# Final norm with tokens on partitions, products of ones at TensorE's beginning, weights centred in two parts, one patch sum put later

**Trace summary.** The page is one execution under the profiler, slowest core; times in us unless marked ns, Lnnn a source line. Parts: engine busy times, 40 slices in busy tenths (PEclk is TensorE's granted clock), DMA queues, the critical chain, the costliest instruction groups (busy, mean ns, idle before and its releaser), DMA issues.

```text
span 313.4 us, 9694 instructions
## 1 busy us (share of the span) xinstructions
PE 268.1 (86%) x4381; PEld 204.9 (65%) x4381; DVE 204.7 (65%) x405; ACT 91.8 (29%) x223; POOL 32.5 (10%) x29
## 2 busy tenths in 40 slices
PE   0999999999798999949888997976899997569865
PEld 0566677778696977738776764756787664435443
DVE  3257869987848567436678488465765461596991
ACT  1023301320000036545225433464324532321210
POOL 1971100210392000000000000000000000000000
PEclk9999999999999999997969999996976999779979
DMA  7999700000000000000003006000000000000001
GB/s 297 421 422 423 316 1 0 2 0 0 0 2 0 2 1 3 0 4 2 2 4 114 22 0 254 33 4 2 1 4 2 0 0 0 1 2 0 0 0 42
DMA packets 2729, 18.70 MB, mean 60 GB/s; under 512 B 464, under 2 KB 784, under 8 KB 1936
## 3 DMA queue, kind: packets, MB, share of 16 engines
q1 hardware_dynamic: 2704, 18.34, 14.7%
HBM read 18.01 MB, written 0.33 MB: 59 GB/s over the span
## 4 chain that ended last, share of the span: by engine, by line
PE 68%; DVE 22%; issue 4%; ACT 3%; DMA 1%; DVEq 0%; ACTq 0%
PE ps L1186 13%; PE ps L1496 7%; PE ps L1733 4%; PE ps L1230 4%; PE ps L1585 3%; PE ps L1594 3%; PE ps L1477 3%; PE ps L1244 3%; PE ps L1696 2%; PE ps L1616 2%; PE ps L1176 2%; PE ps L1645 2%; PE ps L1662 2%; PE ps L1759 1%; DVE big L988 1%
## 5 line engine op out<-in xcount | busy, mean ns | idle before, releaser
L1186 PE MATMUL ps<-big,cwb 128*128 128x384 f32 x120 | 42.6, 508 | 8.1 <-DVE cwb L667 8.1
L1186 PEld LDWEIGHTS ps<-big,cwb 128*128 128x128 f32 x120 | 23.4, 198 | 22.9 <-DVE cwb L667 8.1
L1496 PE MATMUL ps<-xT,wl 128*128 128x320 f32 x88 | 24.5, 434 | 1.3 <-DVE xT L1085 0.9
L1496 PEld LDWEIGHTS ps<-xT,wl 128*128 128x128 f32 x88 | 16.6, 190 | 8.4 <-ACT wguT L351 1.7
L284 POOL TENSOR_TENSOR xs<-xs,big 128x640 f32<-128x640 f32 x14 | 21.5, 1538 | 1.4
L1585 PE MATMUL ps<-wt,big 32*32 32x32 f32 x1280 | 15.7, 203 | 6.3 <-DVE wt L991 2.8
L1585 PEld LDWEIGHTS ps<-wt,big 32*32 32x32 f32 x1280 | 13.8, 114 | 8.8 <-DVE wt L991 3.9
L1034 DVE COPY_PREDICATED wt<-cst,ps 128x320 f32<-128x320 int32 x16 | 8.0, 502 | 17.0 <-PE ps L1594 17.0
L327 ACT COPY pecT<-ps 128x384 f32<-128x384 f32 x12 | 5.7, 479 | 43.4 <-PE ps L1186 43.4
L1594 PE MATMUL ps<-wt,big 32*32 32x32 f32 x1280 | 14.5, 203 | 4.4 <-issue 4.4
L1244 PE MATMUL ps<-wt,pecT 128*128 128x256 f32 x72 | 16.6, 381 | 1.4 <-DVE big L763 1.4
(11 more groups left out here) (284 smaller groups left out, 511.7 us busy)
## 6 DMA issues: line engine op xcount, KB each, us to landing
big<-in_patches SPq DMA_DIRECT2D x6, 960.0 KB, 11.4
wl<-in_layers SPq DMA_DIRECT2D x2, 2176.0 KB, 19.4
wf<-in_ffn SPq DMA_DIRECT2D x1, 2112.0 KB, 16.9
wl<-in_layers SPq DMA_DIRECT2D x2, 1040.0 KB, 15.4
wt<-in_tok SPq DMA_DIRECT2D x1, 1536.0 KB, 23.7
wt<-in_tok SPq DMA_DIRECT2D x1, 768.0 KB, 8.6
cwb<-in_conv SPq DMA_DIRECT2D x1, 640.0 KB, 4.1
cst<-in_constants SPq DMA_DIRECT2D x1, 320.0 KB, 24.0
```

Source lines behind the costliest of these rows:

```text
L1186: last = mm(ps[:, i % 4, 0:GRP], cwc[:, k, c * P:(c + 1) * P], xg[:, g, k, :], start=(k == 0), stop=(k == KC - 1))
L1496: last = mm(ps[:, bank, 0:NT], w(c, j), x[:, c, :], start=(c == 0), stop=(c == CH - 1))
```

**Starting point.**

| what | us |
| --- | --- |
| median of three runs (315.80 to 319.44) | 316.66 |
| the profiled execution, its own time | 315.18 |
| its span in the trace | 313.4 |
| TensorE busy | 268.1 |
| VectorE busy | 204.7 |
| ScalarE busy | 91.8 |
| GpSimd busy | 32.5 |
| VectorE busy in the 10 us from 50 to 60 us | 9.48 |
| TensorE busy in the 6 us from 262 to 268 us | 2.33 |

**Task.**

```python
def layernorm(x): return (x - mean(x)) / sqrt(var(x) + 1e-5)          # over the last axis
def rmsnorm(x, w): return x * rsqrt(mean(x * x) + 1e-6) * w

# 64 images -> 36 patches of 14 x 14 x 3 each -> 4 windows of 9 patches + 1 class token, 256 channels
pe = conv(pixels, conv_w, stride=14)
red = mean of each window's 9 patches
q = ln(red) @ wq;  k, v = split(ln(win) @ wkv)                          # 8 heads of 32
local = red + softmax(q k / 16) v @ proj_w + proj_b                     # each window over its 9 patches
cls = class_emb + (attention of the class query over the 4 windows) @ ga_proj_w + b
h = concat(local @ mod_w + mod_b, cls)                                  # 64 x 5 tokens

x = layernorm(h)
for l in range(2):
    x = x + delta_attention(rmsnorm(x, n1[l])) @ Wo[l]                  # recurrent delta rule along the batch of 64
    g, y = split(rmsnorm(x, n2[l]) @ Wg[l]);  x = x + silu(g) * y @ Wd[l]
h = h + rmsnorm(x, final_norm_w)

n = fp4(layernorm(h))                                                   # blocks of 16, weights rounded the same way
h = h + fp4(silu(n @ fp4(gate).T) * (n @ fp4(up).T)) @ fp4(down).T
```

**Change tried.** The final norm no longer works on `xT` in place. TensorE multiplies `xT`, with tokens as rows of the result, by a diagonal matrix `fwd` of the norm's weights, and sums the squares with tokens on partitions; ScalarE makes one root for each token; VectorE scales the products out of PSUM and adds the old sum in one operation, group by group, with the statistics behind each. The old sum (`hT0 + m0`) is finished in layer 0, transposed at the start of layer 1 in place of one of four filling products (`keep_clock`) and copied to `h1` there. At the beginning TensorE multiplies 32 x 64 pieces of ones 35 times before its first convolution, the convolution weights are centred in two parts (two and three of five slices), and the last of GpSimd's patch sums waits for the second softmax.

```diff
         rs3 = sb("rs3", [P, 3])
+        rsf = sb("rsf", [P, 3])
+        fwd = sb("fwd", [P, CH, P])
         xqT = pf[:, 3 * C:3 * C + CH * NT].rearrange("p (c n) -> p c n", c=CH)
...
                     old = xg[:, g, :, 0:P] if first else xs[:, hf]
+                    if g == 5 and a == 2:
+                        pool.wait_ge(S["attn"], 2)
                     if not first:
...
+                if l:
+                    act_.wait_ge(S["h1_t"], 1)
+                    act_.wait_ge(S["zeros"], 1)
+                    nc.scalar.copy(h1[:, 0:2, :], ps[:, 7, :].rearrange("p (t n) -> p t n", t=2)).then_inc(S["h1"], 1)
+                    nc.scalar.copy(h1[0:64, 2, :], ps[0:64, 6, 0:C]).then_inc(S["h1"], 1)
                 silu_kq(0)
...
                                      ).then_inc(S["silu"], 1)
+                if l == 0:
+                    for c in range(CH):
+                        nc.scalar.activation(fwd[:, c, :], ident, ACT.Copy, scale=vec[:, V_FW + c:V_FW + c + 1]
+                                             ).then_inc(S["h1"], 1)
                 y_out(4, 0)
...
-            act_.wait_ge(S["x"], EACH["x"] * LAYERS + 2)
-            nc.scalar.activation(sqx[:, :, :], xT[:, :, :], ACT.Square).then_inc(S["fin_sq"], 1)
+            for c in range(CH):
+                act_.wait_ge(S["x"], EACH["x"] * LAYERS + 1 + c)
+                nc.scalar.activation(sqx[:, c, :], xT[:, c, :], ACT.Square).then_inc(S["fin_sq"], 1)
             act_.wait_ge(S["fin_ms"], 1)
-            rsqrt(act_, rs[:, :], ps[:, 0, 0:NT], "fin_rs", EPS_RMS, k=1)
-
-            act_.wait_ge(S["h1_t"], 1)
-            act_.wait_ge(S["zeros"], 1)
-            nc.scalar.copy(h1[:, 0:2, :], ps[:, 1, :].rearrange("p (t n) -> p t n", t=2)).then_inc(S["h1"], 1)
-            nc.scalar.copy(h1[0:64, 2, :], ps[0:64, 2, 0:C]).then_inc(S["h1"], 1)
+            rsqrt(act_, rsf[:, 0:2], ps[:, 0:2, 0], "fin_rs", EPS_RMS, k=1)
+            act_.wait_ge(S["fin_ms"], 2)
+            rsqrt(act_, rsf[0:64, 2:3], ps[0:64, 2, 0:1], "fin_rs", EPS_RMS, k=3)
+            act_.wait_ge(S["stats"], 2)
+            rsqrt(act_, rs3[:, 0:1], mv[:, 0, 1:2], "rs3", EPS_LN, k=1)
             act_.wait_ge(S["stats"], 6)
-            rsqrt(act_, rs3[:, :], mv[:, :, 1], "rs3", EPS_LN, k=1)
+            rsqrt(act_, rs3[:, 1:3], mv[:, 1:3, 1], "rs3", EPS_LN, k=3)
             weights_out(6, 9)
...
             dve.wait_ge(S["cw"], 16)
-            v.tensor_reduce(cmean[:, :], cw[:, :, :], AX.X, ALU.add).then_inc(S["cwc"], 1)
-            dve.wait_ge(S["cwc"], 1)
-            v.tensor_scalar(cmean[:, :], cmean[:, :], 1.0 / C, None, ALU.mult).then_inc(S["cwc"], 1)
-            dve.wait_ge(S["cwc"], 2)
-            v.tensor_tensor(cwc[:, :, :], cw[:, :, :], cmean[:, :].unsqueeze(2).broadcast_to([KP, KC, C]),
-                            ALU.subtract).then_inc(S["cwc"], 1)
+
+            def centred(at, end, done):
+
+                k = slice(at, end)
+                v.tensor_reduce(cmean[:, k], cw[:, k, :], AX.X, ALU.add).then_inc(S["cwc"], 1)
+                dve.wait_ge(S["cwc"], done + 1)
+                v.tensor_scalar(cmean[:, k], cmean[:, k], 1.0 / C, None, ALU.mult).then_inc(S["cwc"], 1)
+                dve.wait_ge(S["cwc"], done + 2)
+                v.tensor_tensor(cwc[:, k, :], cw[:, k, :], cmean[:, k].unsqueeze(2).broadcast_to([KP, end - at, C]),
+                                ALU.subtract).then_inc(S["cwc"], 1)
+
+            centred(0, 2, 0)
+            centred(2, KC, 3)
             v.tensor_scalar(cmean9[:, :], cmean[:, :], 1.0 / NP_, None, ALU.mult).then_inc(S["cwc"], 1)
...
                 step(v.tensor_copy(ttc[:, :, :], ic.unsqueeze(1).broadcast_to([P, NG, 32])))
+                if l == 0:
+                    dve.wait_ge(S["m0"], 2)
+                    v.tensor_tensor(hT0[:, :, :], hT0[:, :, :], m0[:, :].unsqueeze(1).broadcast_to([P, CH, NT]), ALU.add
+                                    ).then_inc(S["h0"], 1)
                 dve.wait_ge(S["ss_mm"], EACH["ss_mm"] * l + 1)
...
                     weights(3, 3)
-                else:
-                    v.tensor_tensor(hT0[:, :, :], hT0[:, :, :], m0[:, :].unsqueeze(1).broadcast_to([P, CH, NT]), ALU.add
-                                    ).then_inc(S["h0"], 1)
...
-            dve.wait_ge(S["fin_rs"], 2)
-            dve.wait_ge(S["x"], EACH["x"] * LAYERS + 2)
-            for c in range(CH):
-                v.scalar_tensor_tensor(xT[:, c, :], xT[:, c, :], vec[:, V_FW + c:V_FW + c + 1], rs[:, :], ALU.mult,
-                                       ALU.mult).then_inc(S["fin_y"], 1)
-            dve.wait_ge(S["fin_y"], 2)
-            dve.wait_ge(S["h0"], 1)
-            v.tensor_tensor(hT0[:, :, :], hT0[:, :, :], xT[:, :, :], ALU.add).then_inc(S["fin_y"], 1)
-
-            dve.wait_ge(S["h1"], 2)
-            for p in range(3):
+            def final_norm(p):
+
+                n = P if p < 2 else 64
+                src = ps[0:n, 3, p * C:(p + 1) * C] if p < 2 else ps[0:n, 4, 0:C]
+                dve.wait_ge(S["fin_rs"], 2 if p < 2 else 4)
+                v.scalar_tensor_tensor(h1[0:n, p, :], src, rsf[0:n, p:p + 1], h1[0:n, p, :], ALU.mult, ALU.add
+                                       ).then_inc(S["fin_y"], 1)
+                dve.wait_ge(S["fin_y"], p + 1)
                 v.bn_stats(stt[:, p, :], h1[:, p, :]).then_inc(S["stats"], 1)
-            for p in range(3):
-                dve.wait_ge(S["stats"], p + 1)
+                dve.wait_ge(S["stats"], 2 * p + 1)
                 v.bn_aggr(mv[:, p, :], stt[:, p, :]).then_inc(S["stats"], 1)
-            dve.wait_ge(S["rs3"], 2)
-            dve.wait_ge(S["stats"], 6)
-            for p in range(3):
+
+            def centred_rows(p):
+
+                dve.wait_ge(S["stats"], 2 * p + 2)
+                dve.wait_ge(S["rs3"], 2 if p == 0 else 4)
                 v.tensor_scalar(xn[:, p, :], h1[:, p, :], mv[:, p, 0:1], rs3[:, p:p + 1], ALU.subtract, ALU.mult
                                 ).then_inc(S["xn"], 1)
+
+            dve.wait_ge(S["h1"], 4)
+            dve.wait_ge(S["h1_t"], 2)
+            for p in range(2):
+                final_norm(p)
+            centred_rows(0)
+            final_norm(2)
+            dve.wait_ge(S["xn"], 1)
+            quantize(xn[:, 0, :], "xq")
+            centred_rows(1)
+            centred_rows(2)
             dve.wait_ge(S["xn"], 3)
-            quantize(xn[:, 0, :], "xq")
             quantize(xn[:, 1:3, :].rearrange("p t n -> p (t n)"), "xq")
...
                 for k in range(KC):
+                    if i == 0 and k == 2:
+                        pe.wait_ge(S["cwc"], 6)
                     last = mm(ps[:, i % 4, 0:GRP], cwc[:, k, c * P:(c + 1) * P], xg[:, g, k, :],
...
                 pe.wait_ge(S["xsum"], 8 * hf + 8)
-                pe.wait_ge(S["cwc"], 4)
+                pe.wait_ge(S["cwc"], 7)
                 if hf:
...
+            pe.wait_ge(S["ones"], 1)
+            for _ in range(35):
+                mm(ps[0:32, 7, 0:64], ones[:, 0:32], ones[:, 0:64], start=True, stop=True)
             pe.wait_ge(S["cwc"], 3)
...
                     norm(l, 0)
-                    keep_clock(7, 4)
+                    pe.wait_ge(S["h0"], 1)
+                    for p in range(3):
+                        n = P if p < 2 else 64
+                        for c in range(CH):
+                            o_ = ps[:, 7, C * p + c * P:C * p + (c + 1) * P] if p < 2 else ps[0:64, 6, c * P:(c + 1) * P]
+                            last = nc.tensor.transpose(o_, hT0[:, c, P * p:P * p + n], ident)
+                    last.then_inc(S["h1_t"], 1)
+                    keep_clock(5, 3)
                     pe.wait_ge(S["h"], EACH["h"] * l)
...
-            pe.wait_ge(S["fin_sq"], 1)
-            norm_sum(ps[:, 0, 0:NT], sqx[:, :, :], ones[:, :]).then_inc(S["fin_ms"], 1)
-            pe.wait_ge(S["fin_y"], 3)
-            for p in range(3):
-                n = P if p < 2 else 64
-                for c in range(CH):
-                    o_ = ps[:, 1, C * p + c * P:C * p + (c + 1) * P] if p < 2 else ps[0:64, 2, c * P:(c + 1) * P]
-                    last = nc.tensor.transpose(o_, hT0[:, c, P * p:P * p + n], ident)
-            last.then_inc(S["h1_t"], 1)
+            pe.wait_ge(S["h1"], 2)
+            for c in range(CH):
+                pe.wait_ge(S["x"], EACH["x"] * LAYERS + 1 + c)
+                for p in range(3):
+                    n = P if p < 2 else 64
+                    o_ = ps[:, 3, C * p + c * P:C * p + (c + 1) * P] if p < 2 else ps[0:64, 4, c * P:(c + 1) * P]
+                    last = mm(o_, xT[:, c, P * p:P * p + n], fwd[:, c, :], start=True, stop=True)
+                pe.wait_ge(S["fin_sq"], c + 1)
+                if c:
+                    last.then_inc(S["h1_t"], 1)
+                for p in range(3):
+                    n = P if p < 2 else 64
+                    last = mm(ps[0:n, p, 0:1], sqx[:, c, P * p:P * p + n], ones[:, 0:1], start=(c == 0), stop=(c == CH - 1))
```

(5 more changed lines are left out.)

**Forecast.** TensorE was taken to bound the first 70 us, then alternate with VectorE and ScalarE behind the last residual. 5.0 + 2.3 + 0.8 - 0.3 = 7.8 us, rounded down for the clock, gave 309.2 us, range 306.2 to 312.2.

**Effect.** Run time went down by 2.9%.

The changed kernel takes 306.71 us (median; 304.40 to 308.96) where the kernel before took 316.81 in the same session. The ratio is 0.971 with a 95% interval of 0.9634 to 0.9787, about 9.2 us of the time before. Executions of the changed kernel differ by 4.6 us among themselves, and their spans go with TensorE's mean granted clock: 302.6 us at 0.954, 307.2 at 0.933. Ratios leave disturbed executions out, medians do not, so a ratio is what to compare by.

A forecast was written before the change was run, and what follows sets the result against it.

The forecast's parts named there:

- the norm: Last residual addition to quantisation: transposes and copies moved to layer 1, products before the root; quantisation at about 269.0, 5.0 us back.
- the beginning: Start to the end of the second convolution: ending at about 13.8 us instead of 16.8, 2.3 of these 3.0 counted.
- the softmax: Second half's softmax step, 1.61 us beside GpSimd's last patch sum against 0.23 in the first; moving that sum saves 0.8.
- 0.3 in layer 1: Filling products ahead of layer 1: growing from 2.15 us to about 2.5 with six transposes and three fillers, 0.3 lost.
- slow start: First 20 convolution products: 2.0 us lost at low speed, which products of ones should spend while the weights load.
- The split: Convolution weights centred in parts: two fifths start at about 6.4 us, the rest at 8.4.
- The discount for VectorE: VectorE over nine tenths busy from 50 to 65 us, so only 2.3 of the 3.0 us won earlier were counted.
- The danger named: Gate products all at half speed (3.4 us more), early gain absorbed by VectorE, norm's gain halved: 316.5 us.

**Why the prediction's time held and two of its steps did not.**

**The total.** 309.2 us was forecast with a range of 306.2 to 312.2; 306.71 was measured. The sum behind it was 7.8 us: 5.0 from the norm, 2.3 from the beginning, 0.8 from the softmax, less 0.3 in layer 1. What these four stretches gave in the traces is 2.4, 1.7, 0.7 and less 0.1: 4.7 us, half of the 9.4 between the spans. The time held because the layers (1.8) and the stretch behind the gate products (2.8) also became shorter, which the sum did not have: that the total agrees is in good part luck.

**The main cause.** The gain comes from two parts, the products of ones at the beginning and the rebuilt norm, and not from the norm above all. The kernel before with only the 35 products of ones took 0.9857 of its time (0.9715 to 0.9998), about 4.5 us; with only the norm it took 0.9919 (0.9854 to 0.9984), about 2.6 us. The intervals overlap, so which is larger is not settled; that the norm is over half of the gain, as the sum had it, is not borne out. The parts do not add up either. With the old norm put back and all the rest of the change kept, the kernel took 0.981 of the time before by its median and 0.972 by its two shorter executions, so on top of the rest the norm is worth between nothing and about 4 us of the total. With the 35 products in place both layers took 134.5 and 135.3 us in the two traces with the old norm and 136.8 to 142.0 in the four with the new one. So part of what the norm gives at the gate products may be lost ahead of them, which is not shown, as two executions of one kernel differ by about as much.

**The norm: right mechanism, wrong endpoint.** Forecast was a quantisation at 5.5 us behind the last residual addition, counted on as a gain of 5.0. It began at 6.64, so 3.8 were gained there: the products and the column sums for the norm kept TensorE until 261.98, 2.6 us behind the residual addition where 1.7 was counted, and VectorE's first scaling started 3.1 us behind it instead of 2.2. And the quantisation is not where the next stage starts. The gate products need transposes on TensorE, and ahead of these stand a third piece of weight transposes, held up by ScalarE, and three filling products that ran at about half clock (granted 0.53), 3.3 us instead of 1.78. They ended 1.75 us after the first quantised rows were ready. So 2.4 us arrive at the gate products. The same 15.1 us stand in all four traces with the old norm, 12.4 to 12.9 in the seven with the new one. The low clock itself is not new: with the old norm it falls on the filling products too in two of four traces (3.2 us, granted 0.55 and 0.56), where TensorE waits for the quantised rows anyway, and on the first gate products in the other two. To the end of the first gate products, behind all of this, the old norm took 20.1 to 21.8 us and the new one 17.4 to 18.4. The kernel without those filling products was not tried.

**The beginning: slow start right, split wrong.** That products of ones take over the slow start held: without them, the rest of the change in place, the second convolution ends at 16.66 us instead of 15.11. The split did not do what was forecast (second part of the weights ready at 8.4 us): it came at 9.64, because a multiplication of three numbers a partition took 1.44 us beside GpSimd's first patch sum. With that sum held back the multiplication took 0.17 us and the second convolution ended at 13.91, the forecast 13.8. With the weights centred in one part it ended at 14.69, so as built the split costs 0.4 us. The Trainium skill, "SBUF — State Buffer", section "Who interferes with whom", has VectorE and GpSimd share a pair of ports that one instruction holds to its end, `tensor_scalar` among those that can want it; the trace agrees, as the multiplication of 1.44 us ends at 8.63 us, just behind GpSimd's sum at 8.60, and takes 0.17 without it.

**The discount for VectorE was not needed.** The prediction took 0.7 of the beginning's gain off, as VectorE is over nine tenths busy from 50 to 65 us. The 1.7 us of the second convolution are still 1.7 at the second softmax, 92.72 against 94.42 us: up to 70.67 us the chain of waits of the changed kernel is TensorE's alone, through all the time for which the discount was made.

**The softmax** gave 0.7 us as forecast at 0.8: 1.37 won where the patch sum no longer stands, 0.7 paid at an addition that it now meets.

**What the sum left out.** In layer 0's short products TensorE stops for 2.3 to 2.5 us without a releaser in all five traces with few instructions ahead of it: the kernel before (twice), the norm alone, the changed kernel without the products of ones, and the one with 5 long products. In the six with the 35 short ones the longest such wait is 1.3 us. Five products with the same columns bring it back, so their number does it, not the warm start. Their places say more. Counted from the start, every such wait of 0.45 us or more in the layers' short products, in all eleven traces, stands ahead of one of the same five of TensorE's matmul records, whatever product of the code that is: the 843rd and 971st in layer 0, the 2690th, 2818th and 2945th in layer 1. Within a layer neighbours are 127 or 128 matmuls apart, each with its weight load. So the waits go by the count of instructions and not by the code, and the 35 products ahead shift the code under them. The trace names no releaser; that TensorE waits there for further instructions is a reading. The Trainium skill, "Runtime: NRT & Kernel Launch", section "Instruction fetch mechanics", has instructions refilled in blocks of 256 and the cost of a boundary mostly hidden; the spacing agrees with such blocks, and if these are such waits, they are not hidden here.

**What stays open.** The wait moves more than it goes: layer 1 of the changed kernel has one of 2.7 to 3.0 us where the kernel before has 2.1 to 2.5 and the kernels with the old norm and the 35 products 0.7 and 1.5, and with 5 long products the layers took 137.2 us, not more than 138.6 and 142.0. How much of the layers' 1.8 us belongs to it can't be told from executions that differ by 3.5. Behind the gate products two groups account for the 2.8 us: the first gate products (6.55 us before, 5.0 after) and the second down products (4.49 before, 2.86 after). Both go by the granted clock: 0.76 and 0.63 over these products before, 1.00 after. The first are fast with the old norm as well in two of its four traces, so they are not the change's. The second are slow in all four traces with the old norm (granted 0.62 to 0.63) and in one of seven with the new; why the clock falls there was not found.

**The danger named**, gate products wholly at half clock, did not come (its own terms add up to about 317 us, not to the 316.5 stated): the granted clock is 0.60 from 268 to 272 us, under the filling products, and 1.00 from there to the end.

**What to carry to other kernels.**

Follow a gain to the instruction that the next stage begins with, and read what the engine that runs it has in its queue: a filler that cost no time in the old order can stand in the way in the new one. Before splitting an operation on VectorE, look at what GpSimd does in those microseconds, since each added small instruction can be held for the length of one of GpSimd's. In dense bursts of short instructions, count instructions as well as time: work added far ahead shifts where such waits fall. And where executions of one kernel differ by some us, add a sum up by stretches that repeat, and time single parts against the old kernel.

**What was not expected of the hardware.**

- TensorE's first convolution products in the kernel before took 0.64 us from one weight load to the next, twice the later 0.32, while the profile's granted clock says 1.00 in that stretch. Here durations tell what the clock row doesn't.
- Waits of 2.3 to 2.5 us without a releaser come and go with 120 instructions more or fewer, issued 130 us earlier, and wherever they come, in any of the eleven traces, they stand at the same few counts of TensorE's matmuls.
- One multiplication of three numbers a partition took 1.44 us beside GpSimd and 0.17 alone.
